# The running count of each expert's rows: from TensorE's one-row products to a sum on VectorE

## What was changed

The products of `one` and `run` are left out, so that `RK` holds the counts of the current block alone. `run` already has the same totals on all 112 rows, and DVE takes them from there: a second product `pick * run` lies beside `pick * RK` in a wider `prod`, the sum runs over both, and `run` is increased by the block's totals after that sum. The signal `counted` thus moves from the copy behind the product (ahead of maximum 10) to the addition behind the sum (between maxima 11 and 12). The tile `one` and its memset go.

```diff
-    one = sb("one", [1, S], F32)
-    prod = sb("prod", [S, 2, E], F32)
+    prod = sb("prod", [S, 2, 2, E], F32)
...
                 dve.wait_ge(done["RK"], i - 4)
-                V.tensor_tensor(prod[:], pick[:], bank["RK"][0:S, 0:E].unsqueeze(1).to_broadcast([S, 2, E]),
+                reached(dve, counted, i - 5)
+                V.tensor_tensor(prod[:, :, 1, :], pick[:], run[:].unsqueeze(1).to_broadcast([S, 2, E]), ALU.mult)
+                V.tensor_tensor(prod[:, :, 0, :], pick[:], bank["RK"][0:S, 0:E].unsqueeze(1).to_broadcast([S, 2, E]),
                                 ALU.mult).then_inc(prodded, 1)
-                V.tensor_copy(run[:], bank["RK"][0:S, E:2 * E]).then_inc(counted, 1)
...
-                V.tensor_reduce(position[:].unsqueeze(2), prod[:], AX.X, ALU.add).then_inc(positioned, 1)
+                V.tensor_reduce(position[:].unsqueeze(2), prod[:].rearrange("p k n e -> p k (n e)"), AX.X,
+                                ALU.add).then_inc(positioned, 1)
+                V.tensor_tensor(run[:], run[:], bank["RK"][0:S, E:2 * E], ALU.add).then_inc(counted, 1)
...
                 for n, weights in enumerate((before, all_ones)):
-                    out = bank["RK"][0:S, n * E:(n + 1) * E]
-                    MM(out, one[:], run[0:1, :], start=True, stop=False)
-                    last = MM(out, weights[:], both[:], start=False, stop=True)
+                    last = MM(bank["RK"][0:S, n * E:(n + 1) * E], weights[:], both[:], start=True, stop=True)
```

More of the change, by code:

```diff
@@ L389, in _ @@
         nc.gpsimd.memset(all_ones[:], 1.0).then_inc(spread_set, 1)
-        nc.gpsimd.memset(one[:], 1.0).then_inc(spread_set, 1)
         for k in range(2):
@@ L419, in spread_places @@
             ready, copied, left = (n if isinstance(b, int) else pool.to_reg(n) for n in (b + 1, 2 * b + 2, (b - u) * 16))
-            pool.wait_ge(spread_set, 11)
+            pool.wait_ge(spread_set, 10)
             pool.wait_ge(placed_all, 32)
@@ L962, in step @@
                 pe.wait_ge(router_set, 1)
-                pe.wait_ge(spread_set, 11)
+                pe.wait_ge(spread_set, 10)
             if project:
```

## What the kernel has to compute

```python
x = x + xattn(layernorm(x), ctx, ctx, mask, ...)        # 16 heads
flat = layernorm(x).reshape(-1, 256)                    # 32*112 rows
logits = flat @ router_w.T + router_b                   # 8 experts
topk_vals, topk_idx = jax.lax.top_k(logits, 2)
topk_w = jax.nn.softmax(topk_vals, axis=-1)
for e in range(8):
    cw = jnp.sum(jnp.where(topk_idx == e, topk_w, 0.0), axis=-1)
    y = jax.nn.gelu(flat @ w1[e].T + b1[e], approximate=False)
    out = out + (y @ w2[e].T + b2[e]) * cw[:, None]
x = x + layernorm(out.reshape(b, s, h) + hidden_states)
```

## Baseline

| what | before |
|---|---|
| median of 3 runs | 1159.73 us (1158.34 to 1160.47) |
| the profiled execution | 1153.04 us, span 1151.0 us |
| PE busy | 1007.9 us (88%) |
| DVE busy | 800.5 us (70%) |
| ACT busy | 549.9 us (48%) |
| POOL busy | 541.3 us (47%) |
| one-row products (L1072) | 128 matmul records, first at 137.5 us, last at 646.8 us |

### One profiled run, no edit

The page is one execution under the profiler, slowest core; times in us unless marked ns, Lnnn a source line. Parts: engine busy times, 40 slices in busy tenths (PEclk is TensorE's granted clock), DMA queues, the critical chain, the costliest instruction groups (busy, mean ns, idle before and its releaser), DMA issues. The chain is left out here.

```text
span 1151.0 us, 34115 instructions
## 1 busy us (share of the span) xinstructions
PE 1007.9 (88%) x10726; PEld 826.2 (72%) x10727; DVE 800.5 (70%) x2624; ACT 549.9 (48%) x1241; POOL 541.3 (47%) x756
## 2 busy tenths in 40 slices
PE   2499999999999999999997139999999999999481
PEld 1267778778787787787875128888888888898350
DVE  5888888788888888888874146566565665655278
ACT  1266766677667767776663013233332323233152
POOL 4342465565655656656545323343433433332265
PEclk9799999999999999999998559999999999999686
DMA  9657677777676776766750081111111111120594
GB/s 239 171 153 184 168 180 183 167 176 171 180 178 170 177 184 178 177 171 177 171 125 19 7 360 42 52 48 43 55 41 50 50 41 55 46 46 29 134 275 126
DMA packets 133499, 149.62 MB, mean 130 GB/s; under 512 B 39408, under 2 KB 119114, under 8 KB 132296
## 3 DMA queue, kind: packets, MB, share of 16 engines
q1 hardware_dynamic: 124632, 130.48, 44.1%
q0 software_dynamic: 8816, 18.49, 5.4%
HBM read 94.10 MB, written 54.71 MB: 129 GB/s over the span
## 5 line engine op out<-in xcount | busy, mean ns | idle before, releaser
L681 DVE CUSTOM_DVE_ANT_0 sa<-sa,mask_add 112x375 f32<-112x375 f32 x512 | 281.2, 556 | 71.4 <-PE sa L919 64.7
L510 ACT ACTIVATE pt<-sb 125x448 f32<-125x448 f32 x384 | 205.7, 545 | 115.2 <-PE sb L938 113.4
L1353 ACT ACTIVATE g<-hb,b 128x256 f32<-128x256 f32 x280 | 117.3, 470 | 270.4 <-PE hb L1313 270.4
L919 PE MATMUL sa<-stack 96*112 96x375 f16 x512 | 164.7, 332 | 24.3 <-DMA stack<-spill 21.1
L1242 POOL DMA_INDIRECT y<-ys,put_now x70 | 74.4, 1063 | 225.1 <-DVE ys L1455 214.4
L1311 PE MATMUL hb<-xt,w1h 128*128 128x256 f16 x560 | 153.2, 274 | 1.7 <-DVE xt L1434 1.7
L1441 DVE CAST hh<-g 128x512 f16<-128x512 f32 x140 | 59.7, 427 | 135.3 <-ACT g L1353 135.1
L1313 PE MATMUL hb<-xt,w1l 128*128 128x256 f16 x560 | 153.3, 274 | 0.0
L1312 PE MATMUL hb<-xt,w1h 128*128 128x256 f16 x560 | 153.2, 274 | 0.0
L1328 PE MATMUL yb<-w2l,hh 128*128 x560 | 152.7, 273 | 0.0
L1327 PE MATMUL yb<-w2h,hh 128*128 x560 | 152.7, 273 | 0.0
(11 more groups left out here) (243 smaller groups left out, 2374.8 us busy)
## 6 DMA issues: line engine op xcount, KB each, us to landing
stack<-spill SPq DMA_DIRECT2D x192, 149.8 KB, 3.9
w_in<-in_w SPq DMA_DIRECT2D x32, 512.0 KB, 6.3
ct<-in_ctxT SPq DMA_DIRECT2D x32, 375.0 KB, 4.9
spill<-kh SPq DMA_DIRECT2D x64, 187.5 KB, 2.7
w_halves<-w_out SPq DMA_DIRECT2D x32, 256.0 KB, 2.7
spill<-qh SPq DMA_DIRECT2D x64, 112.0 KB, 3.0
y<-y SPq DMA_DIRECT2D x16, 448.0 KB, 11.2
spill<-kl SPq DMA_DIRECT2D x32, 187.5 KB, 3.1
```

The source lines that it names most:

```text
L510: nc.scalar.activation(pt[0:KC, n, :], sbk[n % NS][0:KC, 0:HG * S], ACT.Exp, scale=SCORE_SCALE).then_inc(b_exp[n], 1)
L681: V.tensor_tensor_reduce(sa[h % NA][0:S, 0:T], sa[h % NA][0:S, 0:T], mask_add[:], 1.0, -3.0e38, ALU.add, ALU.max, top[:, u, h:h + 1]).then ...
L919: MM(sa[h % NA][0:S, 0:T], stack[0:96, u, h // 2, T + q:T + q + S], stack[0:96, u, h // 2, 0:T], start=True, stop=True).then_inc(a_scored[ ...
```

## Timing with the edit

Run time went down by 1.1%.

The kernel after the change took 1145.22 us (1143.80 to 1147.43, 3 runs) against 1159.73 us: 0.9886 of the time before, with a 95% interval of 0.9851 to 0.9920. The profiled execution had a span of 1143.3 us; it took 1145.22 us itself. The profiled execution of the kernel before was faster than its three timed runs, so the two profiles lie 7.8 us apart (1153.04 against 1145.22 us) and the medians 14.5 us; the traces are read here for their steps and not for the total.

What follows compares the result with a forecast made beforehand. TensorE was taken to bound the attention stage; 0.56 us or slightly more saved, less a new wait of 0.1 to 0.2 us, left 0.4 to 0.5 us net, times 28 steps some 13 us: 1146 us, range 1139 to 1153 us.

Steps and rivals of the forecast that it cites:

- That TensorE bounds the stage: Attention stage: TensorE's longest kind of wait sums to 1.8 us, so what leaves its stream shortens a step unless a new wait opens.
- The size of what goes: TensorE's two counts per step: two one-row fp32 pairs of 0.28 us go, 0.56 us, perhaps 0.05 to 0.1 us more.
- The new wait for the bank: Third chunk of the values: the counts' bank comes free later, behind the addition; likely wait about 0.1 to 0.2 us a step.
- VectorE's chain moving up: VectorE hangs on TensorE through the scores and ScalarE, so it moves up as TensorE arrives some 0.56 us earlier.
- The net of 0.4 to 0.5 us a step: Each step where TensorE is full: the saving less the new wait for the bank, times 28, some 13 us.
- That the last blocks lie in a drain: Last few of 32 blocks: TensorE waits there anyway, so only about 28 blocks were counted for the gain.
- The sum of 13 us: Whole kernel: net 0.4 to 0.5 us a step times 28 steps, giving 1146 us.
- The strongest case against: VectorE does not move up; 28 steps wait for the late addition, 0.1 us net each: about 1163 us; chance of slower 0.04.

## Afterwards

### Why the prediction was right in time, and wrong in three of its terms

The main cause of the gain: the two pairs of one-row fp32 passes, with their weight loads, stood in the stream of TensorE, which bounded the step. With these products put back on a row of zeros, and everything else as changed, the kernel took 1167.14 us, 1.0036 of the kernel before (1162.77 us beside it): all of the gain of 14.5 us was gone. With only one of the pairs left out a regular step fell from 17.74 to 17.36 us, about half of the way.

- That TensorE bounds the stage, and that a shorter stream shortens the step: right for the regular step, which went from 17.74 to 17.06 us. It was not the only bound close by. With the step shortened, the reads of queries and keys or the expert weights land too late in some steps, and only 15 of the first 25 steps kept the regular length.
- The size of what goes, 0.56 us and perhaps 0.05 to 0.1 us more: too small. It was 0.81 us a step. The prediction took two times 0.28 us between the starts of a pair and of the product behind it. It left out most of the gap of 0.15 us between the first bf16 product and the second pair, and the gap ahead of the first pair: from the transposes ahead to the maxima behind, 1.08 us became 0.27 us. The Trainium skill, in "TensorE: Matmul & The Clock Gate", section "LDWEIGHTS (loading the stationary operand)", says that a weight load takes its time by its columns and not by its rows. The trace of the kernel before agrees: the load of one fp32 row of 112 took a median of 171 ns, no less than the 126 ns for 112 rows in bf16, though the two differ in type too.
- The new wait for the bank, 0.1 to 0.2 us a step: right. The addition that frees the bank runs behind the sum, and with it moved ahead, behind maximum 10, a regular step fell from 17.05 to 16.93 us, so the wait cost 0.12 us. That TensorE would find it in spite of VectorE's chain moving up was right too.
- The net of 0.4 to 0.5 us a step: mis-sized for the reason above. It was 0.81 - 0.12 = 0.69 us; 26 steps of that are 17.9 us.
- That the last blocks lie in a drain where TensorE waits anyway, so that nothing is to be had there: wrong. In the drain the blocks follow each other through a chain from POOL's marks over VectorE and TensorE's counts to the positions and back to POOL, and the counts are a link of it. The last five steps took 46.9 us before and 43.3 us after, and with the one-row products put back on a row of zeros they took 47.4 us. VectorE's wait for the counts at that end fell from 6.6 to 2.1 us. TensorE waited there, but others waited for it.
- What the prediction had no term for: transfers that land late. With the reads of queries and keys cut to a quarter in both kernels, the difference was 22.3 us (1157.06 against 1134.78 us), close to what their traces show in the steps (17.9 us) and the drain (4.2 us). With the full reads the stretch from the first to the last count shortened by 13.4 us only, in the traces of the two kernels, so about 9 us of the gain were taken back. 2.5 us of that went in one step, the 26th from the first count, which took 17.49 us before and 20.04 us after. The late transfers are the reads and the expert weights: ScalarE's wait for the weights was 6.9 us in the kernel before, 13.9 us in the changed one and 0.4 us in the changed one with its reads cut to a quarter.

The sum of 13 us thus met the measured 14.5 us partly by luck, because two errors balanced: products worth more than forecast, in the steps and in the drain, and transfers that took a part back. The strongest case against, that the late addition would make the kernel slower, did not come: the wait is there, at about a seventh of what the products had cost.

### What to carry to other kernels

In a dense stream of products read what a small product costs from the start of its neighbour ahead to the start of its neighbour behind, not from its own row or the distance to the next: the gap ahead of it counts too, here 0.10 of the 0.81 us. When the busiest engine is relieved, look at the next bound before the gain is multiplied by the number of steps: a transfer that just arrived in time has lost that slack. And an engine that waits in a drain can still be a link in the chain that sets the drain's length; ask who waits for it.

### What the runs showed of the hardware that was not expected

- A product of one fp32 row with 8 columns, which computes almost nothing, held TensorE for about 0.4 us (0.81 us for two), and two bf16 products over 112 rows with the same 8 columns took 0.08 us to the start of the next product, at a granted clock of 1.0 of full speed in both.
- The time of one kernel differed more between the sets than the change is worth: the kernel before had medians from 1159.72 to 1184.93 us. Transfers landed later in the slowest set, where the write of the lower query halves took a median of 3.9 us to land in the changed kernel with half the weight transfer, against 3.0 us in the first trace of the changed kernel.
- With steps shortened from 17.74 to 17.05 us, the read of queries and keys took a median of 5.2 us from issue to landing over the whole span, against 3.9 us before, though its bytes were the same. It was 5.0 us also in the run with the one-row products put back, so the shorter step alone does not explain it, and its cause stays open.
